# Graph attention on one core: an order of the opening, of the s rows, of the finishing and of the last steps

**Profile.** How to read it: one execution, slowest core, us unless ns; L and a number is a source line. 1 busy time by engine, 2 the same in 40 slices (tenths; PEclk the granted TensorE clock), 3 DMA queues, 4 the chain that set the end, 5 groups by cost and what they waited for, 6 DMA issues and landing times. The chain is left out here.

```text
span 1622.2 us, 55469 instructions
## 1 busy us (share of the span) xinstructions
PE 1538.5 (95%) x25049; PEld 1461.0 (90%) x25049; DVE 1538.4 (95%) x2064; ACT 1500.4 (92%) x1548; POOL 125.1 (8%) x88
## 2 busy tenths in 40 slices
PE   7788889999999999999999999999999999999995
PEld 6688889999999999999999998999989999999995
DVE  6799999999989999999999998999989999999996
ACT  6699999999999999999999998999989999999993
POOL 6300000011000110010100110000100101001200
PEclk9799999999999999999999999999999999999998
DMA  6668899999998999988999899889998999999860
GB/s 187 169 160 225 193 238 225 230 232 249 262 247 226 234 233 265 260 222 225 257 264 223 227 251 273 219 225 253 230 265 235 238 228 258 268 232 227 218 159 15
DMA packets 370671, 366.89 MB, mean 226 GB/s; under 512 B 275840, under 2 KB 301312, under 8 KB 370432
## 3 DMA queue, kind: packets, MB, share of 16 engines
q1 hardware_dynamic: 369392, 362.80, 88.9%
q10 hardware_dynamic: 1040, 0.52, 0.1%
HBM read 291.70 MB, written 4.46 MB: 183 GB/s over the span
## 5 line engine op out<-in xcount | busy, mean ns | idle before, releaser
L1092 PE MATMUL psum<-weights,maskB 128*128 128x132 f16 x12288 | 1405.7, 223 | 0.0
L1089 PE MATMUL psum<-weights,edge_cols 128*128 128x264 f16 x4096 | 1142.2, 279 | 45.3 <-DVE maskB L783 43.9
L1092 PEld LDWEIGHTS psum<-weights,maskB 128*128 128x128 fp8e4 x12288 | 1053.3, 98 | 66.9
L1097 PE MATMUL psum<-weights,maskB 128*128 128x66 f16 x4096 | 803.9, 196 | 0.0
L1095 PE MATMUL psum<-weights,maskB 128*128 128x66 f16 x4096 | 796.7, 195 | 0.0
L949 ACT ACTIVATE below<-hbig,steep 128x1024 fp8e4<-128x1024 f32 x672 | 704.5, 1142 | 33.0 <-DVE maskB L783 31.8
L949 ACT ACTIVATE below<-s_first,steep 128x1024 fp8e4<-128x1024 f32 x672 | 705.4, 1140 | 27.5 <-DVE maskB L783 26.0
L783 DVE TENSOR_TENSOR maskB<-below,edge_cols 128x2048 uint16<-128x2048 uint16 x512 | 625.8, 1222 | 48.7 <-issue 23.5
L1089 PEld LDWEIGHTS psum<-weights,edge_cols 128*128 128x128 fp8e4 x4096 | 401.8, 98 | 53.3 <-DVE maskB L783 25.8
L1097 PEld LDWEIGHTS psum<-weights,maskB 128*128 128x128 fp8e4 x4096 | 400.7, 98 | 0.0
L1095 PEld LDWEIGHTS psum<-weights,maskB 128*128 128x128 fp8e4 x4096 | 395.0, 96 | 0.0
(11 more groups left out here) (103 smaller groups left out, 385.0 us busy)
## 6 DMA issues: line engine op xcount, KB each, us to landing
region<-in_adj_dram SPq DMA_DIRECT2D x256, 1024.0 KB, 7.8
hbig<-sd_scratch SPq DMA_DIRECT2D x16, 512.0 KB, 6.5
s_first<-sd_scratch SPq DMA_DIRECT2D x12, 512.0 KB, 6.4
edge_cols<-region SPq DMA_TRANSPOSE x256, 7.6
x_res<-in_x_dram SPq DMA_DIRECT2D x8, 512.0 KB, 6.8
out_dram<-x_res SPq DMA_DIRECT2D x16, 256.0 KB, 6.5
weights<-in_x_dram SPq DMA_DIRECT2D x7, 512.0 KB, 7.1
weights<-in_x_dram ACTq DMA_DIRECT2D x1, 512.0 KB, 4.2
```

The source lines that it names most:

```text
L1089: nc.tensor.matmul(acc_u[it][:, ::2], edge_cols[:, group % 2, j, cols], weights_all[:, k, ::2], start=k == 0, stop=False, skip_group_check ...
L1092: nc.tensor.matmul(acc[it][:, h::H], maskB[:, t % NMASK, h, cols], w[:, h::H], start=False, stop=False, skip_group_check=True)
L1097: last = nc.tensor.matmul(acc[it][:, H - 1:2 * H:H], mB, w[:, H - 1::3 * H], start=False, stop=False, skip_group_check=True)
```

**Old kernel.**

| what | value |
|---|---|
| median of three runs | 1621.05 us |
| the profiled execution: its own time, its span | 1624.13 us, 1622.2 us |
| TensorE (PE), VectorE (DVE), ScalarE (ACT) busy | 1538.5, 1538.4, 1500.4 us |
| first and last matmul of `products` begin | 84.9 us, 1605 us |
| VectorE: one sign operation / masks of a step / edges of a unit | 750 / 1222 / 1237 ns |
| ScalarE: one sign operation | 1142 ns |
| DMA engines busy, mean of the 16, queue 1 | 88.9% of the span |

**Computes.**

```python
h = jnp.maximum(_layernorm(x, axis=-1), 0.0)
x = x + _L0_gnn_ref(h, adj, W, a, gamma, beta)

def _L0_gnn_ref(x, adj, W, a, gamma, beta):
    h = (x @ W).reshape(n, heads, head_dim)
    src = jnp.einsum('nhd,d->nh', h, a[:head_dim, 0])
    dst = jnp.einsum('nhd,d->nh', h, a[head_dim:, 0])
    e = src[:, :, None] + dst.T[None, :, :]
    e = jnp.where(e > 0, e, ALPHA * e)                  # ALPHA = 0.2
    e = jnp.where(adj[:, None, :] > 0, e, NEG_INF)
    attn = jax.nn.softmax(e, axis=-1)
    out = jnp.einsum('nhm,mhd->nhd', attn, h).reshape(n, heads * head_dim)
    mu = jnp.mean(out, axis=-1, keepdims=True)
    var = jnp.var(out, axis=-1, keepdims=True)
    return (out - mu) / jnp.sqrt(var + LN_EPS) * gamma + beta
```

**Patch.** Ten places change. On TensorE: one group of 18 warm-up matmuls instead of 5 and 12, the wait for `W a` moves behind the first transpositions, the first two quarters of `s_first` are turned before the last products of the opening, the column sum takes the last eight tiles straight from `hbig` (16 matmuls instead of 8, without GpSimd's last addition), and the last three steps are done for four row tiles and then for the other four. `negd`, `steep`, the copy of the turned s and the copy of the column sum go from VectorE to ScalarE, the parts of the mean go to GpSimd, and four sign operations of the first block go to ScalarE. SyncE sends the s rows in 8 halves instead of 4 wholes (units 22 to 29 in the first block, every third unit from 7 to 28 in the others, where they were at 22, 24, 26 and 28), issues a transpose before the next load in three units of four, and reads the residual and stores later. `finish_rows` runs at steps 5 to 29 and 33 to 57 instead of 5 to 43.

```diff
-    WARM = 5, 12
+    ROWS_AT = (22, 23, 24, 25, 26, 27, 28, 29), (7, 10, 13, 16, 19, 22, 25, 28)
+    TAIL = 3
+    FINISH_K = (5, 7, 11, 13, 15, 19, 21, None, 27, 29), (33, 35, 39, 41, 43, 47, 49, None, 55, 57)
+    BETA_K = 25
+    WARM = 18
...
-            return [0] if t % 2 == 0 or t % 8 == 7 else [0, 1]
+            return [0] if t % 2 == 0 or t % 8 == 7 or t < NT and t % 16 == 5 else [0, 1]
...
-            def rows(b, h):
-
-                sp.dma_start(s_rows[b % 2][:, h], sd_dram[h, b * BI:(b + 1) * BI].partition_broadcast(P)).then_inc(rows_loaded[b % 2], 16)
+            def rows(b, piece):
+
+                h, half = divmod(piece, 2)
+                cols = slice(half * BI // 2, (half + 1) * BI // 2)
+                sp.dma_start(s_rows[b % 2][:, h, cols],
+                             sd_dram[h, b * BI:(b + 1) * BI][cols].partition_broadcast(P)).then_inc(rows_loaded[b % 2], 16)
 
...
+                    if u % GR > 0:
+                        turn(u)
                     if u + NADJ < UNITS:
                         load(u + NADJ)
-                    turn(u)
-                    if b + 1 < BLOCKS and ub in (22, 24, 26, 28):
-                        if ub == 22:
+                    if u % GR == 0:
+                        turn(u)
+                    at = ROWS_AT[0 if b == 0 else 1]
+                    if b + 1 < BLOCKS and ub in at:
+                        if ub == at[0]:
                             sp.wait_ge(hsum_copied, 1)
                             sp.wait_ge(sd_stored, 16)
-                            sp.wait_ge(scaled, 2 * WSTEPS // 2)
+                            if b == 0:
+                                sp.wait_ge(scaled, 2 * WSTEPS // 2)
                             sp.wait_ge(masks_made, b * NT + 1)
-                        rows(b + 1, (ub - 22) // 2)
-                    if ub == 1 and b > 0:
+                        rows(b + 1, at.index(ub))
+                    if ub == 2 and b > 1:
+                        store(b - 2, 1)
+                    if ub == 6 and b > 0:
                         residual(b - 1)
-                    if ub == 19 and b > 0:
+                    if ub == 21 and b > 0:
                         store(b - 1, 0)
-                    if ub == 29 and b > 0:
-                        store(b - 1, 1)
+                store(BLOCKS - 2, 1)
...
-            sum_tiles(PSTEPS - 1)
...
+                pool.wait_ge(hsum_copied, 1)
+                step = chain()
+                step(nc.gpsimd.tensor_copy(mean_rows[0:32].rearrange("p h c -> p (h c)"), hsum[0:32]))
+                step(nc.gpsimd.tensor_copy(part16, hsum[:, :]))
+                step(nc.gpsimd.tensor_tensor(split[:, 0], hsum[:, :], part16, ALU.subtract))
+                step(nc.gpsimd.tensor_copy(mean_rows[32:64].rearrange("p h c -> p (h c)"), split[32:64, 0]))
+                step(nc.gpsimd.tensor_copy(part16, split[:, 0]))
+                step(nc.gpsimd.tensor_tensor(split[:, 1], split[:, 0], part16, ALU.subtract))
+                nc.gpsimd.tensor_copy(mean_rows[64:96].rearrange("p h c -> p (h c)"), split[64:96, 1]).then_inc(mean_made, 1)
+                pool.sem_clear(pool_step)
...
-            nc.vector.tensor_scalar(negd[:, :, :].rearrange("p t h -> p h t"), sd[:, H:2 * H, :], -1.0, None, ALU.mult)
-            nc.vector.tensor_scalar(steep[:, :, :].rearrange("p t h -> p h t"), sd[:, H:2 * H, :], -STEEP, None, ALU.mult).then_inc(steep_made, 1)
...
-            dve.wait_ge(s_turned, 1)
-            nc.vector.tensor_copy(sd_st, psturn[:, 0:4 * P].rearrange("p (k n) -> p k n", n=P)).then_inc(s_copied, 1)
...
-                def mean_parts():
...
-                    if t == 0:
-                        nc.vector.tensor_copy(hsum[:, :], phsum).then_inc(hsum_copied, 1)
-                    if t == 1:
-                        mean_parts()
...
-                        if k == 4:
+                        if k == BETA_K:
                             add_beta(b - 1)
-                        if 5 <= k < 45 and k % 2 == 1:
-                            finish_rows(b - 1, (k - 5) // 20, (k - 5) % 20 // 2)
+                        for q in range(2):
+                            if k in FINISH_K[q]:
+                                finish_rows(b - 1, q, FINISH_K[q].index(k))
...
+            nc.scalar.activation(negd[:, :, :].rearrange("p t h -> p h t"), sd[:, H:2 * H, :], ACT.Copy, scale=-1.0)
+            nc.scalar.activation(steep[:, :, :].rearrange("p t h -> p h t"), sd[:, H:2 * H, :], ACT.Copy, scale=-STEEP).then_inc(steep_made, 1)
...
+            act.wait_ge(s_turned, 1)
+            nc.scalar.activation(sd_st, psturn[:, 0:4 * P].rearrange("p (k n) -> p k n", n=P), ACT.Copy).then_inc(s_copied, 1)
+            act.wait_ge(hsum_made, 1)
+            nc.scalar.activation(hsum[:, :], phsum, ACT.Copy).then_inc(hsum_copied, 1)
...
-            warm(WARM[0])
+            warm(WARM)
             pe.wait_ge(wt_copied, 1)
             pe.wait_ge(a_loaded, 16 * 2 * H)
             nc.tensor.matmul(pmisc[:, F:F + 2 * H], WT, Asd, start=True, stop=True).then_inc(wa_made, 1)
-            pe.wait_ge(wa_copied, 1)
 
...
-            warm(WARM[1])
+            def first_rows(q):
+
+                h, half = divmod(q, 2)
+                for t in range(4):
+                    last = nc.tensor.transpose(pfirst[q][:, t * P:(t + 1) * P],
+                                               sd[:, h, 4 * half + t:4 * half + t + 1].broadcast_to([P, P]), ident[:, :])
+                last.then_inc(first_turned, 1)
+
             turn_rows(0)
             for st in range(PSTEPS):
                 if st + 1 < PSTEPS:
                     turn_rows(st + 1)
+                else:
+                    for q in range(2):
+                        first_rows(q)
+                if st == 0:
+                    pe.wait_ge(wa_copied, 1)
 
                 pe.wait_ge(hnT_copied, st + 1)
...
-            pe.wait_ge(tiles_summed, PSTEPS - 1)
+            for t in range(NT - PG, NT):
+                nc.tensor.matmul(phsum, ones[:, :], hbig[:, t * H * HA:(t + 1) * H * HA], start=t == NT - PG, stop=False)
+            pe.wait_ge(tiles_summed, PSTEPS - 2)
             for t in range(PG):
                 last = nc.tensor.matmul(phsum, ones[:, :], tile_sums[:, t].rearrange("p h c -> p (h c)"),
-                                        start=t == 0, stop=t == PG - 1)
+                                        start=False, stop=t == PG - 1)
...
-                def products(t):
+                def products(t, its):
...
-                    for it in range(IB):
+                    for it in its:
...
-                    last.then_inc(masks_used, 1)
-
-                for t in range(STEPS):
-                    products(t)
+                    return last
+
+                for t in range(STEPS - TAIL):
+                    products(t, range(IB)).then_inc(masks_used, 1)
+                for its in (range(IB // 2), range(IB // 2, IB)):
+                    for t in range(STEPS - TAIL, STEPS):
+                        last = products(t, its)
+                        if its[-1] == IB - 1:
+                            last.then_inc(masks_used, 1)
```

More of the change, by code:

```diff
@@ L758, in _ @@
                 dve.wait_ge(coefs_made, 1)
+                dve.wait_ge(steep_made, 1)
                 def signs(t):
@@ L766, in signs @@
                     elif k == 0:
-                        dve.wait_ge(rows_loaded[b % 2], 16 * H * ((b + 1) // 2))
+                        dve.wait_ge(rows_loaded[b % 2], 32 * H * ((b + 1) // 2))
                     for h in dve_signs(t):
@@ L944, in signs @@
                     elif k == 0:
-                        act.wait_ge(rows_loaded[b % 2], 16 * H * ((b + 1) // 2))
+                        act.wait_ge(rows_loaded[b % 2], 32 * H * ((b + 1) // 2))
                     if t >= DEEP:
@@ L1014, in _ @@
                 last.then_inc(h_made, 1)
[L1015 to L1023, removed]
+            for q in range(2, 2 * H):
+                if q == 4:
+                    pe.wait_ge(h_copied, PSTEPS)
+                first_rows(q)
             pe.wait_ge(first_copied, 1)
```

**Estimate beforehand.** It took TensorE as the engine to feed, VectorE as bounding the first block and shorter gaps as costing later ones; 2 + 5 + 10 + 3 = 20 us off 1621 gave 1601 us, between 1590 and 1613.

**After the run.** Faster: a run takes 2.2% less time than it did.

The changed kernel took 1582.71 us, median of four runs (1582.23 to 1585.72), against 1620.65 us before; the ratio is 0.9779, 95% interval 0.9759 to 0.9799. That is 38 us less; forecast were 20, with 1590 us as the lower end.

The account below looks back on a forecast made before the run.

Parts of the forecast that it names:

- The opening: Before the first mask: turning rows first brings the stage forward about 3 us, longer ScalarE list may return 1; 2 us counted.
- The first block: First block: four sign operations of 0.75 us and about 2 us of mean parts and sum's copy leave saturated VectorE; 5 us.
- Blocks 1 to 7: Later blocks: half rows, transpose ahead of load and spread finishing shorten waits put down to crowded transfers; 10 us.
- the share of VectorE's idle time that would go: Later blocks: about a quarter to a third of VectorE's 35 us of unnamed and transposed-edge waits goes; 10 us.
- The tail: Kernel's end: with last steps done in halves of four tiles, finishing starts about 3.5 us earlier; 3 us.
- The way to the other side: ScalarE holds the first block, s rows collide with transposes in every block: 1628 us; slower by over 0.3% had chance 0.06.
- The 1 us that a later start of ScalarE's weights was to cost: Opening: ScalarE's longer list before the weights, two small copies and the column sum, may give back 1 us.

**Why the prediction was wrong.**

It forecast 1601 us, between 1590 and 1613, and 1582.71 us were measured. It gave the right direction and, of its four terms, three of about the right size, two of them in part by luck; the fourth, blocks 1 to 7, was mis-sized by a factor of three, and so the time lay below the range.

**The opening, 2 us forecast, 1.7 measured** (first mask at 81.9 instead of 83.6 us). The size held, the reasoning did not: VectorE's waits for TensorE at its copies of turned rows, which the change was to shorten, grew from 6.9 to 10.6 us. The first copy of turned rows started 3 us earlier (15.50 instead of 18.54 us), but TensorE was then granted the lower of its two clock levels from about 14 to 31 us, and the stage gave the head start back: its last copy of `sd` began at 63.93 us, before the change at 63.53 us. The gain lies behind it: 18.0 us from there to the first mask instead of 20.1 us. Copies had left VectorE there and two quarters of `s_first` were turned beforehand; these were not tried apart. In another run with the same opening instructions the first mask began at 78.0 us, so that the 1.7 us are in part luck.

**The first block, 5 us forecast, 5.9 measured** (206.2 to 200.3 us). VectorE is full there in both kernels (19.68 to 20.00 of each 20 us from 80 to 280 us), and four sign operations of 0.75 us and the mean's parts were taken off it, which fits; they were not put back alone. The size has some luck in it. With the transpose's order, the s rows and the finishing put back, and only the lighter work of VectorE, the opening and the tail left of the change, the block still took 202.3 us, 3.9 us less. And in a run that changed nothing of the first block and only spread the finishing of the later ones, it took 204.4 us, so that about 2 us is scatter.

**Blocks 1 to 7, 10 us forecast, 30.8 measured.** The failed step is the share of VectorE's idle time that would go: of 35 us, in which VectorE waited for nothing named or for transposed edges, it counted on a quarter to a third, and gave no reason for the share. In these blocks VectorE stood idle for 41.4 us before the change and for 3.9 us after it, so nine tenths went. It put the idle time down to transfers crowded by the s rows, the residual and the stores, with the transpose ahead of the load as one item of several. The main cause of the measured outcome is that item. With nothing changed in the kernel before but the transpose issued ahead of the next 1 MB load (in three units of four), the time fell from 1619.93 to 1593.89 us, 26 us; with the old order alone put back into the changed kernel it rose from 1582.71 to 1595.97 us, 13 us. The median landing of a transpose went with the order each time: 4.9 and 5.0 us with the transpose first, 7.6 and 8.0 us behind the load. The Trainium skill (DMA: Bandwidth & Descriptors, Queues, rings and completion order) says that on each DMA engine descriptors are consumed in ring order. The trace agrees: the second transpose of a group, the one that lost the load ahead of it, landed 3.1 us after its issue instead of 7.1 us, while the third and fourth, which still stand behind one, landed at 8.5 and 8.6 us instead of 9.5 and 9.0.

Why this was worth nearly the whole wait and not a third of it: the four transposes of a group must all have landed before the first mask of its eight steps, and SyncE can begin with them only when TensorE has released the edge buffer. TensorE needs 22.8 us for eight steps, and VectorE works some masks ahead of it. From the first issue of a group to its last landing it took 19.8 us in the median before the change, and over 21 us in 15 groups of 56; VectorE stood idle before the first masks of 21 groups, all of which took 19.5 us or more, and each of these masks began 0.3 to 0.6 us after the last landing. After the change it took 16.9 us, and over 21 us in no group. So every group was near its limit, and the s rows and the residual, with which a group took 20.5 to 22.5 us against 18.1 to 18.9 us for the others (medians), tipped those over it. With one load less ahead of the last transposes they no longer mattered: with the s rows put back in a clump the changed kernel took 1585.24 us. And VectorE had little with which to catch up. It worked about 181 of the 187 us of a block (1227.69 of 1270 us between 290 and 1560 us), while TensorE needs 183, so that 37.5 us less of idle time brought 30.8 us.

The 43.9 us that TensorE waited for masks, which the prediction set beside this, are those of the whole execution: 24.1 us of them lie before the end of the first block and 19.7 us behind it.

The spread of the finishing was a smaller term: 5.5 us when put back alone (1588.19 us), 6.4 us when added alone to the kernel before (1613.57 against 1619.93 us). The order's two prices, 26 us when added to the kernel before and 13 us when taken out of the changed one, differ, and no run separates what makes the difference. The s rows alone were not spread in the kernel before. In the changed kernel with the load first, s rows, finishing, residual and stores together were worth 7.5 us (1603.49 against 1595.97 us), so the s rows are a small term there also.

**The tail, 3 us forecast, 2.9 measured.** Finishing began 3.1 us before the last matmul's end instead of 0.2 us before it.

**The way to the other side**, with ScalarE holding the first block and the s rows colliding in every block, came in one part only: ScalarE was as full as VectorE (19.66 to 20.00 of each 20 us from 80 to 180 us, where it had 18.46 to 20.00 before), so its room was used up there, yet the block got shorter. The 1 us that a later start of ScalarE's weights was to cost is not seen either; they were done at 75.8 us, instead of at 77.4 us.

**What stays open.** With the order, the s rows and the finishing all put back, the changed kernel still took only 1603.49 us. The opening, the first block and the tail explain 9 of the 17.8 us between the two profiled executions, its own and that of the kernel before. The other 9 us lie in blocks 1 to 7, where the two kernels do the same work in the same order up to the last three steps, and no run tells where they come from. It may be how the transfers happen to fall: the kernel before ran from 1610.64 to 1625.52 us over all its runs. But the kernel with all three put back, whose transposes land as late, ran from 1601.53 to 1606.1 us, so scatter alone is not shown to be the reason.

**What to carry to other kernels.**

When one queue carries both bulk prefetch and a small transfer that an engine needs next, issue the small one first; look at its median landing and at which steps the engine idles, for a wait that the profile does not name at every head of a group is likely a transfer. Ask for each such group how long it takes from its first issue to its last landing, and how long it may take: when most are near the limit, a load less ahead of them is worth nearly all of the idle time. Where two engines need nearly the same time for a block, price an idle stretch of either at nearly its full length, and try such an order alone: here it brought 26 of 38 us when added alone, and cost 13 when taken out alone. Judge a matmul stream near its limit by matmuls issued in a stretch, not by busy time.

**What the runs showed of the hardware.**

**The granted clock of the opening.** The changed kernel turns the first rows 3 us earlier, but between 10.8 and 17.5 us TensorE now stands idle for 2.7 and for 2.0 us, where warm-up matmuls kept it at work from 11.7 us on before. Its granted clock stayed at 1.00 (2.4 GHz) there before the change and fell to 0.50 (1.2 GHz) in the changed kernel, from about 14 to 31 us. Busy time by stretch, first of the kernel before:

```profile
20.00:40.00 20.00, 18.46 (x160) 17.59 (x160) 19.07 (x92) 14.36 (x38) 15.04 (x21) 1.00 0.38 152
```

then of the changed kernel:

```profile
16.00:18.00 2.00, 0.53 (x3) 0.53 (x4) 2.00 (x9) 2.00 (x6) 0.52 (x2) 0.50 1.20 290
...
24.00:28.00 4.00, 4.00 (x21) 4.00 (x21) 0.10 (x1) 1.90 (x6) 1.44 (x2) 0.50 0.86 344
28.00:32.00 4.00, 4.00 (x30) 4.00 (x29) 3.96 (x19) 2.36 (x7) 0.41 (x3) 0.76 0.02 6
```

and of the run with the load put first, whose opening has the same instructions:

```profile
20.00:22.00 2.00, 2.00 (x16) 2.00 (x17) 2.00 (x10) 0.40 (x2) 1.17 (x2) 0.84 1.02 400
22.00:24.00 2.00, 2.00 (x21) 2.00 (x20) 0.86 (x10) 0.48 (x1) 0.94 (x3) 1.00 1.03 412
```

In that run the full clock came back by 22 us instead of about 31 us, and its first mask stood at 78.0 us instead of 81.9. So an opening of the same instructions ended 3.9 us earlier where the clock came back earlier; that is one execution, and the three others with this opening had their first mask at 81.4 to 81.7 us. The kernel before was at 0.50 later in its opening instead (from about 56 to 67 us), where the changed one was at 1.00:

```profile
60.00:64.00 4.00, 4.00 (x20) 4.00 (x21) 0.20 (x1) 1.44 (x4) 0.00 (x0) 0.50 0.70 40
```

(of the kernel before). So each of the two ran a part of its opening at the lower level, and the opening's size of 1.7 us holds for these two executions only.

**Issuing a transpose behind queued work takes SyncE's own time.** A transpose took 1.25 us to issue where little was queued (595.95 us in the kernel before) and 5.06 us right behind a second load (602.53 us); the median issue was 1841 ns before and 1287 ns in the changed kernel. In blocks 1 to 7 the third transpose of a group took 3.69 us to issue in the median before, with two loads issued since the first transpose, and 1.40 us after, with one.

**A load of 1 MB ahead in the queue cost a transpose 4 us.** The second transpose of a group landed 7.1 us after its issue with such a load between it and the first, and 3.1 us without, in the medians of 56 groups (3.6 us with nothing but the order changed in the kernel before).
